# Graph layer with experts: weight loads moved to another queue and an earlier stage, and a ring of four in the output stage

### What does this kernel compute?

```python
def layer(x, src, dst, edge_attr, edge_weight):          # x [6250, 256], 100000 edges, dst sorted
    xn = layernorm(x) * ln1_g + ln1_b                    # of x, itself a layernorm of the input
    q, k, v = (heads(xn @ W + b) for W, b in ((Wq, bq), (Wk, bk), (Wv, bv)))   # 8 heads of 32
    ep = edge_attr @ We + be
    s = einsum('ehd,ehd->eh', q[dst], k[src] + ep[:, None, :]) * 32 ** -0.5 * edge_weight[:, None]
    attn = segment_softmax(s, dst)
    out = segment_sum(attn[:, :, None] * v[src], dst)
    x = x + alpha * (out.reshape(n, 256) @ Wo + bo)
    xn = layernorm(x) * ln2_g + ln2_b
    return x + beta * (gelu(xn @ W1 + b1) @ W2 + b2)     # W1 [256, 1024], W2 [1024, 256]

x = x + layer(layernorm(x), src, dst, edge_attr_64, edge_weight)
xf = layernorm(x)
mask = one_hot(top_k(xf @ Wg + bg, 2)).sum(-2)           # 2 of 8 experts
h = gelu(einsum('td,edh->teh', xf, E1) + eb1)            # E1 [8, 256, 512], E2 [8, 512, 256]
x = x + einsum('ted,te->td', einsum('teh,ehd->ted', h, E2) + eb2, mask)
```

### Which lines change?

Expert weights: the four loads of the feed-forward stage go from ScalarE's queue to POOL's, in a block part of POOL that waits for their arrival at its end. Dense weights: the eleven loads of the output stage (Wo, bo, alpha, W1, W2, b1, gain, bias, b2, beta, Wg) go to the start of the second edge pass on the same SP queue, ahead of its loads of v rows. Output stage: xs_o and h0 become rings of four pairs, with loops unrolled by four; attn, attnT and the PSUM banks stay at two. To make room, temporaries of setup, the softmax and the second edge pass lie in buffers that are idle then.

```diff
--- before.py
+++ after.py
@@ -83,13 +83,11 @@
         win_base = t.sb("win_base", [P, SCOLS])
         tile_i = t.sb("tile_i", [P, SCOLS], i32)
         win_i = t.sb("win_i", [P, SCOLS], i32)
-        ends_g = t.sb("ends_g", [P, SCOLS, 2 * P], i32)
+        SPAN = SCOLS * P
+        ends_g = g.r1[:, 0:2 * SPAN].bitcast(i32).rearrange("p (c e) -> p c e", c=SCOLS)
+        ew_g, rel_g, srcf_g, key_g, ok_g = (g.r1[:, (2 + n) * SPAN:(3 + n) * SPAN].rearrange("p (c e) -> p c e", c=SCOLS)
+                                            for n in range(5))
         dst_g, src_g = ends_g[:, :, 0:P], ends_g[:, :, P:2 * P]
-        ew_g = t.sb("ew_g", [P, SCOLS, P])
-        rel_g = t.sb("rel_g", [P, SCOLS, P])
-        srcf_g = t.sb("srcf_g", [P, SCOLS, P])
-        key_g = t.sb("key_g", [P, SCOLS, P])
-        ok_g = t.sb("ok_g", [P, SCOLS, P])
         relb_g = t.sb("relb_g", [P, SCOLS, P], bf16)
         windows = t.sb("windows", [P, 8, TABLE_WINDOWS])
         windows_i = t.sb("windows_i", [P, TABLE_WINDOWS], i32)
...
@@ -739,7 +737,7 @@
 
     with ExitStack() as ctx:
         t = Tools(nc, ctx)
-        sT = t.sb("sT", [P, CHUNK_STEPS, P])
+        sT = g.kv_rows.rearrange("p n s c -> p (n s c)")[:, 0:CHUNK].rearrange("p (j e) -> p j e", e=P)
         fwd = g.r1[:, 0:CHUNK]
         bwd = g.r1[:, CHUNK:2 * CHUNK]
         ends = t.sb("ends", [P, 2])
...
@@ -885,13 +883,14 @@
         place = t.sb("place_v", [P, RING, UNIT])
         far = t.sb("far_v", [P, 2, UNIT, P], bf16)
         one_p = t.sb("one_pv", [P, 1])
-        onehot = t.sb("onehot_v", [P, RING, UNIT, P])
+        onehot = g.gap[:, 0:RING * UNIT * P].rearrange("p (r s e) -> p r s e", r=RING, s=UNIT)
         sum_ps = [t.ps(f"sum_ps{r}", [P, 512]) for r in range(RING)]
         v_in = [t.sem(f"ag_v_in{r}") for r in range(RING)]
         placed, selected, weighted = t.sem("ag_placed"), t.sem("ag_selected"), t.sem("ag_weighted")
         cleared, exp_in = t.sem("ag_cleared"), t.sem("ag_exp_in")
         far_ready = t.sem("ag_far")
         summed, added = t.sem("ag_summed"), t.sem("ag_added")
+        dense_in = t.sem("ag_dense_in")
         block = ctx.enter_context(nc.Block())
         v_steps = a.v_d.rearrange("(n p) d -> p n d", p=P)
 
@@ -900,6 +899,18 @@
 
         @block.sync
         def _(sp):
+            sp.dma_start(g.wo[:], a.Wo.rearrange("(c p) n -> p c n", p=P)).then_inc(dense_in, 16)
+            sp.dma_start(g.bo[:, 0, :], bcast(a.bo, [P, D])).then_inc(dense_in, 16)
+            sp.dma_start(g.alpha[:], bcast(a.alpha, [P, 1])).then_inc(dense_in, 16)
+            w1, w2, b1, b2, beta, gain, bias = g.ffn_weights
+            sp.dma_start(w1[:], a.W1.rearrange("(c p) n -> p c n", p=P)).then_inc(dense_in, 16)
+            sp.dma_start(w2[:], a.W2.rearrange("(c p) n -> p c n", p=P)).then_inc(dense_in, 16)
+            with nc.allow_non_contiguous_dma(reason="short vectors"):
+                for into, vector in ((b1, a.b1), (gain, a.ln2_g), (bias, a.ln2_b)):
+                    sp.dma_start(into[:], vector.rearrange("o (c p) -> p (o c)", p=P)).then_inc(dense_in, 16)
+            sp.dma_start(b2[:], bcast(a.b2, [P, D])).then_inc(dense_in, 16)
+            sp.dma_start(beta[:], bcast(a.beta, [P, 1])).then_inc(dense_in, 16)
+            sp.dma_start(g.wg[:], a.Wg.rearrange("(c p) n -> p c n", p=P)).then_inc(dense_in, 16)
             with sp.Fori(0, LAPS) as i:
                 for r in range(RING):
                     j = i * RING + r
@@ -907,6 +918,7 @@
 
                     sp.wait_ge(summed, j + 1)
                     sp.dma_start(v[:, r, :, 0:D], v_steps[:, bass.ds(base, UNIT), :]).then_inc(v_in[r], 16)
+            sp.wait_ge(dense_in, 16 * 11)
 
         @block.scalar
         def _(act):
...
@@ -994,35 +1006,35 @@
 
 
     PAIRS_W = WINDOWS // 2
+    AHEAD = 4
     with ExitStack() as ctx:
         t = Tools(nc, ctx)
-        xs = t.sb("xs_o", [P, 2, 2, D])
-        h0 = t.sb("h0", [P, 2, 2, D])
+        xs = t.sb("xs_o", [P, AHEAD, 2, D])
+        h0 = t.sb("h0", [P, AHEAD, 2, D])
         rs = t.sb("rs", [P, WINDOWS, HEADS])
         attn = t.sb("attn", [P, 2, 2, D])
         attnT = t.sb("attnT", [P, 2, 2, D])
-        wo, bo, alpha = t.sb("wo", [P, KC, D]), t.sb("bo", [P, 1, D]), t.sb("alpha", [P, 1])
+        wo, bo, alpha = g.wo, g.bo, g.alpha
         st, tmp = t.sb("st_o", [P, WINDOWS, 6]), t.sb("tmp_o", [P, 3, WINDOWS])
         tp = [t.ps(f"tp_o{u}", [P, 512]) for u in range(2)]
         ps = [t.ps(f"ps_o{u}", [P, 512]) for u in range(2)]
-        w_in, x_in = t.sem("ao_w_in"), [t.sem("ao_x_in0"), t.sem("ao_x_in1")]
+        x_in = [t.sem(f"ao_x_in{r}") for r in range(AHEAD)]
 
         chain, attn_ready, turned, attnT_ready = t.sem("ao_chain"), t.sem("ao_attn"), t.sem("ao_turned"), t.sem("ao_attnT")
         bo_ready, with_bo = t.sem("ao_bo"), t.sem("ao_with_bo")
         h0_ready, proj_ready, x1_ready, stats = t.sem("ao_h0"), t.sem("ao_proj"), t.sem("ao_x1"), t.sem("ao_stats")
-        ffn_in = t.sem("ao_ffn_in")
         var_ready, root_ready, mv_ready = t.sem("ao_var"), t.sem("ao_root"), t.sem("ao_mv")
         block = ctx.enter_context(nc.Block())
         x_w = a.x.rearrange("(w p) d -> p w d", p=P)
 
         def pairs(eng, step, tail):
 
-            trips = (PAIRS_W - tail) // 2
+            trips = (PAIRS_W - tail) // AHEAD
             with eng.Fori(0, trips) as i:
-                for u in range(2):
-                    step(i * 2 + u, u, i, True)
-            for n in range(trips * 2, PAIRS_W):
-                step(n, n % 2, n // 2, n + tail < PAIRS_W)
+                for r in range(AHEAD):
+                    step(i * AHEAD + r, r, i, True)
+            for n in range(trips * AHEAD, PAIRS_W):
+                step(n, n % AHEAD, n // AHEAD, n + tail < PAIRS_W)
 
         @block.sync
         def _(sp):
@@ -1031,27 +1043,13 @@
                 sp.wait_ge(h0_ready, n + 1)
                 sp.dma_start(xs[:, u, :, :], x_w[:, bass.ds(n * 2, 2), :]).then_inc(x_in[u], 16)
 
-            sp.dma_start(wo[:], a.Wo.rearrange("(c p) n -> p c n", p=P)).then_inc(w_in, 16)
-            sp.dma_start(bo[:, 0, :], bcast(a.bo, [P, D])).then_inc(w_in, 16)
-            sp.dma_start(alpha[:], bcast(a.alpha, [P, 1])).then_inc(w_in, 16)
-            sp.sem_inc(h0_ready, 2)
-
-            w1, w2, b1, b2, beta, gain, bias = g.ffn_weights
-            sp.dma_start(w1[:], a.W1.rearrange("(c p) n -> p c n", p=P)).then_inc(ffn_in, 16)
-            sp.dma_start(w2[:], a.W2.rearrange("(c p) n -> p c n", p=P)).then_inc(ffn_in, 16)
-            with nc.allow_non_contiguous_dma(reason="short vectors"):
-                for into, vector in ((b1, a.b1), (gain, a.ln2_g), (bias, a.ln2_b)):
-                    sp.dma_start(into[:], vector.rearrange("o (c p) -> p (o c)", p=P)).then_inc(ffn_in, 16)
-            sp.dma_start(b2[:], bcast(a.b2, [P, D])).then_inc(ffn_in, 16)
-            sp.dma_start(beta[:], bcast(a.beta, [P, 1])).then_inc(ffn_in, 16)
-            sp.dma_start(g.wg[:], a.Wg.rearrange("(c p) n -> p c n", p=P)).then_inc(ffn_in, 16)
+            sp.sem_inc(h0_ready, AHEAD)
             pairs(sp, load, 0)
-            sp.wait_ge(ffn_in, 128)
 
         @block.gpsimd
         def _(pool):
             def add_bias(n, u, i, more):
-                pool.wait_ge(h0_ready, n + 3)
+                pool.wait_ge(h0_ready, n + 1 + AHEAD)
                 nc.gpsimd.tensor_tensor(h0[:, u, :, :], h0[:, u, :, :], bcast(bo[:], [P, 2, D]), ALU.add).then_inc(with_bo, 1)
 
             pool.wait_ge(bo_ready, 1)
...
@@ -1082,13 +1081,12 @@
                 dve.wait_ge(proj_ready, n + 1)
                 dve.wait_ge(with_bo, n + 1)
                 nc.vector.scalar_tensor_tensor(g.acc[:, bass.ds(n * 2, 2), 0:D], ps[u][:].rearrange("p (s d) -> p s d", s=2),
-                                               alpha[:], h0[:, u, :, :], ALU.mult, ALU.add).then_inc(x1_ready, 1)
-                dve.wait_ge(x1_ready, n + 3)
+                                               alpha[:], h0[:, r, :, :], ALU.mult, ALU.add).then_inc(x1_ready, 1)
+                dve.wait_ge(x1_ready, n + 1 + AHEAD)
                 for s in range(2):
                     nc.vector.bn_stats(st[:, bass.ds(n * 2 + s, 1), :], g.acc[:, bass.ds(n * 2 + s, 1), 0:D]).then_inc(stats, 1)
 
-            dve.sem_inc(x1_ready, 2)
-            dve.wait_ge(w_in, 48)
+            dve.sem_inc(x1_ready, AHEAD)
             nc.vector.tensor_scalar(bo[:], bo[:], alpha[:], None, ALU.mult).then_inc(bo_ready, 1)
             link(nc.vector.tensor_scalar(rs[:], g.acc[:, 0:WINDOWS, D:ACC], TINY, None, ALU.max))
             link(nc.vector.reciprocal(rs[:], rs[:]))
@@ -1107,15 +1105,15 @@
                 act.wait_ge(turned, n + 1)
                 nc.scalar.copy(attnT[:, u, :, :].rearrange("p s d -> p (s d)"), tp[u][:]).then_inc(attnT_ready, 1)
 
-            def normed_x(n, u, i, more):
+            def normed_x(n, r, i, more):
                 if more:
-                    take_turned(n + 1, 1 - u)
```

(53 more changed lines are left out.)

### What does the profiler show before the change?

The page is one execution under the profiler, slowest core; times in us unless marked ns, Lnnn a source line. Parts: engine busy times, 40 slices in busy tenths (PEclk is TensorE's granted clock), DMA queues, the critical chain, the costliest instruction groups (busy, mean ns, idle before and its releaser), DMA issues. The chain is left out here.

```text
span 2921.2 us, 47211 instructions
## 1 busy us (share of the span) xinstructions
PE 2361.6 (81%) x9899; PEld 1821.6 (62%) x9900; DVE 1764.3 (60%) x2720; ACT 1216.3 (42%) x2623; POOL 1369.2 (47%) x1630
## 2 busy tenths in 40 slices
PE   1998777777787777733999999875999995899998
PEld 0655455555555555522676777654888884788887
DVE  6656777677777777777777777662444448222222
ACT  0213322232332323323999999742445440333332
POOL 2007777777777777730444444330000000577776
PEclk9998877777877777765999999997999996999999
DMA  6229999999999999931888888734111110344443
GB/s 139 93 96 323 342 339 338 337 342 338 341 339 346 337 343 341 339 104 59 251 252 251 255 251 252 224 101 153 54 47 52 52 49 7 58 72 72 72 71 59
DMA packets 457743, 576.32 MB, mean 197 GB/s; under 512 B 51667, under 2 KB 391205, under 8 KB 457591
## 3 DMA queue, kind: packets, MB, share of 16 engines
q0 software_dynamic: 88624, 248.91, 28.4%
q1 hardware_dynamic: 248568, 208.62, 23.4%
q10 hardware_dynamic: 120526, 118.52, 11.7%
HBM read 425.17 MB, written 150.71 MB: 197 GB/s over the span
## 5 line engine op out<-in xcount | busy, mean ns | idle before, releaser
L559 POOL DMA_INDIRECT x_or_keys<-kv_table,k_stage x832 | 787.9, 947 | 258.3 <-issue 230.2
L710 PE MATMUL q_ps<-r,onehotT 128*128 x1664 | 579.6, 509 | 97.8 <-ACT onehotT L639 96.2
L988 PE MATMUL sum_ps<-v_rows,onehot_v 128*128 128x264 f32 x1984 | 474.1, 392 | 59.7 <-ACT onehot_v L924 53.4
L710 PEld LDWEIGHTS q_ps<-r,onehotT 128*128 128x128 f32 x1664 | 405.0, 255 | 185.1 <-issue 115.4
L988 PEld LDWEIGHTS sum_ps<-v_rows,onehot_v 128*128 128x128 f32 x1984 | 362.9, 190 | 170.9 <-ACT onehot_v L924 100.5
L578 DVE TENSOR_TENSOR x_or_keys<-x_or_keys,ep_ps 128x1024 f32<-128x1024 f32 x208 | 253.2, 1217 | 233.8 <-DMA x_or_keys<-kv_table,k_stage 226.8
L645 ACT COPY k_stage<-src 128x4 int32 x204 | 39.4, 193 | 706.9 <-DVE x_or_keys L578 701.0
L919 ACT ACTIVATE far_v<-iota_row,place_v 128x128 bf16<-128x128 f32 x992 | 314.1, 387 | 43.2 <-POOL place_v L937 28.4
L950 DVE TENSOR_TENSOR v_rows<-v_rows 128x1024 f32<-128x1024 f32 x248 | 303.1, 1223 | 37.3 <-DMA v_rows<-v_by_step 19.7
L585 DVE TENSOR_TENSOR x_or_keys<-x_or_keys,q_ps 128x1024 f32<-128x1024 f32 x208 | 252.5, 1214 | 57.9 <-PE q_ps L710 57.2
L694 PE MATMUL ep_ps<-we,ef 128*128 128x64 f32 x832 | 163.1, 328 | 139.8 <-DVE x_or_keys L578 132.1
(11 more groups left out here) (270 smaller groups left out, 3058.9 us busy)
## 6 DMA issues: line engine op xcount, KB each, us to landing
v_rows<-v_by_step SPq DMA_DIRECT2D x248, 512.0 KB, 4.4
v_by_step<-x_or_keys ACTq DMA_DIRECT2D x208, 512.0 KB
ef<-in_ef_t SPq DMA_DIRECT2D x832, 32.0 KB
x_or_keys<-kv_table,k_stage POOLq DMA_INDIRECT x832
kv_table<-x_or_keys SPq DMA_DIRECT2D x50, 256.0 KB, 2.0
expert_w<-in_E ACTq DMA_DIRECT2D x2, 4096.0 KB, 21.1
x_or_keys<-in_x SPq DMA_DIRECT2D x1, 6400.0 KB, 27.2
xs_o<-in_x SPq DMA_DIRECT2D x25, 256.0 KB, 2.7
```

What stands on the lines that cost most here:

```text
L559: nc.gpsimd.indirect_dma_start(out=k[:, p, s, :], out_offset=None, in_=a.kv_d, in_offset=bass.IndirectOffsetOnAxis(ap=stage[:, p, s:s + 1] ...
L710: last = nc.tensor.matmul(q_ps[p % 2][:, s * D:(s + 1) * D], onehotT[:, p % 2, s, :], g.q[:, bass.ds(win, 1), :].rearrange("p o d -> p (o ...
L988: last = nc.tensor.matmul(sum_ps[r][:, 0:ACC], onehot[:, r, s, :], v[:, r, s, :], start=(s == 0), stop=(s == UNIT - 1))
```

### How fast was the old version?

| | us |
|---|---|
| median of three runs | 2923.29 |
| profiled execution | 2923.02 |
| its span in the trace | 2921.2 |
| second edge pass, about 1357 to 1891 | 534 |
| output stage, about 1891 to 1989 | 98 |
| feed-forward stage, about 1989 to 2408 | 419 |
| DVE's clearing of the accumulator, 1360.51 to 1371.79 | 11.28 |
| issue of the eleven dense loads on the SP queue, 1891.60 to 1903.54 | 11.94 |
| issue of the four expert loads on ScalarE's queue, 1989.36 to 2017.13 | 27.77 |
| DVE's updates in the output stage (L1084) waiting for POOL, 12 times | 20.9 |

### What did the forecast say?

Three places bound it: ScalarE's queue at the feed-forward start, load waits at the output start, one dependent chain in the output round. 24.7 + 8.3 - 1 = 32 us saved, so 2891 us, 8 in 10 between 2882 and 2902.

### Faster or slower?

New time over old: 0.9898, so faster.

The median after the change is 2893.91 us (2891.96 to 2898.19, four runs), against 2924.25 us before (2923.01 to 2926.3, four runs): 30.3 us less, a ratio of 0.9898 with a 95% interval of 0.988 to 0.9915. The profiled execution took 2898.19 us, the slowest of the four, with a span of 2896.3 us.

A forecast was written before the change was run, and what follows sets the result against it.

The forecast's parts named there:

- The main cause, ScalarE's queue: Feed-forward start: TensorE idles 25.8 us behind ScalarE's four expert-weight issues; on POOL's queue it should start 24.7 us earlier.
- The start of the output stage: Output stage start: DVE's 7.2 us wait for alpha and ScalarE's 1.78 for x both go, about 8.3 us.
- The ring of four: Output stage, steady state: nothing expected; the 6.37 us round and DVE's 20.9 us of waiting for POOL stay.
- The reason given: Output stage round: ScalarE copies pair n+1 before norming pair n, so no link of the 6.37 us waits for a buffer.
- the cost in the second edge pass: Second edge pass: first v load about 12 us later, nearly all hidden by the 11.28 us accumulator clearing; 1 us charged.
- The strongest counter-case: Feed-forward trips: POOL's 77 us of descriptors cost 1.6 us in each of 25 trips, 2931 us; chance of slower 0.03.

### Why was the prediction right, and where its sizes were off?

The change moved four loads of expert weights from ScalarE's queue to POOL's, moved eleven dense loads from the output stage to the start of the second edge pass, and gave the output stage rings of four pairs. The time fell from 2924.25 to 2893.91 us, by 30.3; the forecast was 2891 us, within 2882 to 2902.

**The main cause, ScalarE's queue, was forecast at 24.7 us and is 24.7 us in the trace.** ScalarE's instruction stream issued the four loads for 27.77 us, and the semaphore increment that TensorE waits for stood behind them. TensorE's operand was complete at 1992.53 and its first up-projection matmul began at 2017.32; now the operand is complete at 1991.07 and the matmul begins at 1991.13. With this part alone undone the kernel took 2918.11 us, 24.2 above the changed one; with this part alone applied it took 2903.54 us, 23.6 below the kernel before in its series. What TensorE had waited for was ScalarE's release behind the issues, and not the data: the two 4 MB loads took 15.5 and 27.8 us from issue to landing on POOL's queue and 15.1 and 27.0 on ScalarE's, and they now travel beside the first trips. TensorE did 188 matmuls in the first 40 us of the stage with DMA engines 0.83 busy, and 186 before with 0.18. Why the issues held ScalarE that long is not shown: they ended 0.3 us after the second 4 MB load had landed (at 2017.13 and 2016.87, and again at 2011.22 and 2010.97 in the kernel with this part undone), so their length may have followed the transfers. The Trainium skill, "Perfetto Trace Analysis", section DMA Optimizations, says that where generating descriptors is the bottleneck, balancing DMAs across the sync, scalar and GPSIMD engines may help. Here moving them helped, and the issue time fell from 27.77 us on ScalarE to 5.3 on POOL; that generating descriptors filled the 27.77 us is not shown. The Trainium skill, "DMA: Bandwidth & Descriptors", section Issuing engines are not separate DMA queues, calls the sequencer time saved usually small beside the transfer. Here it was 27.77 us beside landings of 15.1 and 27.0 us, and the measurement decides.

**The start of the output stage was forecast at 8.3 us and is 8.5.** DVE had waited 7.2 us for alpha, third of the dense loads, and ScalarE 1.8 us for x behind all of them; now DVE waits 0.6 us, for no transfer, and ScalarE not at all. From the end of the second edge pass to the first update it took 18.46 us, now 9.92. With the dense loads put back alone the kernel took 2901.08 us, 7.2 above the changed one, and that stretch took 19.05 us.

**The ring of four was forecast to give nothing in steady state, and gave nothing.** From first to last of the stage's 25 updates it took 75.20 us before and 75.13 after; with rings of two in the changed kernel the time was 2892.37 us, against 2893.91. The reason given also held. ScalarE copied the transposed pair n+1 before it normed the x of pair n, and that copy waits for a division that DVE does only after its previous update. So norm (1.09 us) and POOL's addition (1.27) stood on the round, and no buffer can take them off. Norming first, with nothing else changed, brought the round of two pairs from 6.37 to 4.92 us and less (mean 4.75) and the time to 2873.5 us, 20.4 us less. The forecast for that run had been 14 us, by adding the links that remain to 5.1 us a round. From first to last update it now took 57.0 us instead of 75.1, 18.1 less; the rest of the 20.4 is not traced to a stage. Norming first with rings of two took 2879.69 us; whether the ring of four pays once the order is turned stays open.

**The term that was mis-sized is the cost in the second edge pass: 1 us charged, about 2 measured for the loads, and 2.96 for the whole pass between the two profiled executions.** The claim was that the 11.28 us clearing of the accumulator hides nearly all of the delay of the first v load, and that ScalarE runs ahead meanwhile. The load was issued 12.1 us later, as forecast, and that alone the clearing would nearly hide. But a load has to land too: it was issued 1.3 us before the clearing ended and landed 4.3 us after its issue. So DVE's first weighing came 17.22 us after the start of the pass instead of 14.19, and TensorE, 0.89 busy in this pass, made its first matmul 18.54 us after the start instead of 16.44. In all three kernels without the dense loads in the pass that matmul came at 16.44 us, released by ScalarE's one-hot matrix; in all five with them at 18.00 to 18.54, within 0.2 us of the end of DVE's first weighing.

The whole pass took 535.93, 536.22, 536.44, 536.79 and 536.88 us in the five kernels with the loads in it, and 533.48, 534.70 and 535.64 in the three without. Their means differ by 1.8 us, but that mixes two kinds: TensorE's granted clock was back at 2.4 GHz early in four of the five and in only one of the three (the kernel before), and a late rise alone made 1.2 us between two kernels with the same pass. With the clock alike the loads cost 2.2 us (early) and 2.0 us (late) up to the tenth addition to the accumulator. The remaining 0.7 of the 2.96 us arise after it, and the kernel with the dense loads put back in the output stage but the temporaries still moved has them as well (495.70 us after that addition, against 495.45 in the changed kernel and 494.76 in the kernel before). So the loads do not explain them; whether the placement of the temporaries does, or they are scatter, stays open. All this rests on eight single profiles.

**Sum.** With the sizes of the two profiled executions, 24.73 + 8.54 - 2.96 is 30.3 us, against 32 forecast and 30.3 measured between the medians; that it meets the medians to a tenth is luck, as runs of the changed kernel lay from 2891.96 to 2898.19. Of the 2.6 us by which 2893.91 lies above the forecast before rounding (2923.29 - 32), 1.7 are the terms (the second edge pass cost 2.0 more and the output stage gave 0.2 more than forecast), and 1.0 is the reference itself, whose median was 2924.25 once it was run beside the change.

**The strongest counter-case was priced far too high.** It let POOL spend 77 us on descriptors for the 10,432 packets that ScalarE's queue had used, and every trip of the feed-forward stage lose 1.6 us. POOL's four issues took 5.3 us (1.23, 1.73, 1.78 and 0.56), the transfers were 2,304 packets, and the 25 trips took 399.01 us against 399.59.

### What carries over to other kernels?

A load whose data is needed much later can still stand on the critical path, by the time that its issue holds the instruction stream of an engine that another engine waits for: look in the timeline for an engine's queue whose DMA issues end just where a long idle time of another engine ends. Before adding buffers, follow one round of the loop and ask of each link whether it waits for a free buffer or stands there by program order; only the first kind gets shorter, and here two swapped statements gave 20.4 us where four buffers gave none. A move of loads to an earlier stage is paid by the first load that then stands behind them; work that is to hide the delay has to last until that load has landed, not only until it is issued.

### What did the runs show of the hardware that was not expected?

The same four loads, 9.45 MB, were 10,432 packets on ScalarE's queue and 2,304 on POOL's, and their issue held ScalarE for 27.77 us (0.48, 5.87, 14.84 and 6.49) and POOL for 5.3. ScalarE's last issue ended 0.3 us after the second 4 MB load landed, in both kernels that have the loads there; POOL's ended 24 us before. The small expert bias of 16 KB took 22.9 us from issue to landing on ScalarE's queue and 29.2 on POOL's, where the second 4 MB load ahead of it took 27.0 and 27.8.

At the start of the second edge pass, with the same work and no wait for v rows, the granted clock in the second 4 us of matmuls was 1.00 in the kernel before and 0.71 in the one with the dense loads put back, after the same idle time of 17.3 us. Its rise did not come at the same instruction in both, and a weighing of DVE shortly behind it began 1.3 us later against the start of the pass. In the kernel with nothing moved but the expert loads, whose pass is that of the kernel before, it was 0.71 as well, and the pass took 1.2 us more. Differences of one or two microseconds between single profiles of this kernel can be no more than that.
